# Pass three gathers into a ring of twenty steps, ten dense tiles between the passes, coefficients and biases as bf16 pieces

### What does this kernel compute?

```python
h = jnp.maximum(_layernorm(x), 0.0)
for W, b in ((W1, b1), (W2, b2), (W3, b3)):       # edges plus a loop at every node, no activation between
    h = h @ W
    msg = h[src] * (dinv[src] * dinv[dst])[:, None]
    h = segment_sum(msg, dst) + b
x = x + h
h = jnp.maximum(_layernorm(x), 0.0)
x = x + h @ Wm        # Wm is 256 x 256, zero but for the edges whose ends are both under 256
```

### What was edited?

Pass three's gathers go into a ring of twenty steps (four of `msg`, four each of `hd` and `vout`, three in the histogram's `olo`, five in the room of the weights). Its first step issues twenty steps of gathers, and each later step the one nineteen ahead. Ten dense tiles leave pass two for the stretch between the passes, where there are now fourteen. The three coefficients are split into three bf16 pieces each by five linked VectorE operations a step, and so are the three bias rows, once; 27 pieces are transposed and multiplied in bf16 where there were three in f32.

```diff
+LATE = 10
+DEEP = 20
@@ plan
-            left = DENSE - LEAD - len(steps) - GAP
+            left = DENSE - LEAD - len(steps) - GAP - LATE
...
-            alone(4)
+            alone(LATE + 4)
@@ GpSimd
+            def gather_states(e):
+                k = edge_pass(e)
+                if k == 2:
+                    pool.wait_ge(ps_ready, 2 * e + 2)
+                elif e >= 2 * STEPS + DEEP:
+                    pool.wait_ge(ps_ready, 2 * (e - DEEP) + 8 + 2)
+                else:
+                    pool.wait_ge(ps_ready, 2 * 2 * STEPS + 8)
+                slots = idx_slots if k == 2 else idx_slots3
+                for u in range(2):
+                    gather(gathered(e)[:, u, :], states[0:2 * T, :] if k == 2 else states, slots[:, e % STEPS, u:u + 1],
+                           gather_done(e)[0])
...
-                    pool.wait_ge(ps_ready, 2 * e + 2)
-                    slots = idx_slots if k == 2 else idx_slots3
-                    for u in range(2):
-                        gather(msg[:, p, u, :], states[0:2 * T, :] if k == 2 else states, slots[:, e % STEPS, u:u + 1], v_ld[p])
+                    if k == 2:
+                        gather_states(e)
+                    elif e == 2 * STEPS:
+                        for ahead in range(e, e + DEEP):
+                            gather_states(ahead)
+                    elif e + DEEP - 1 < 3 * STEPS:
+                        gather_states(e + DEEP - 1)
@@ VectorE, every step of pass three
+            def split_alphas(q, done):
+                pieces = al27[:, q, :, 0:27].rearrange("p u (i j k) -> p u i j k", i=3, j=3)
+                def replicated(a):
+                    return a.rearrange("p u (j k) -> p u j k", j=1).broadcast_to([P, 2, 3, 3])
+                dve.wait_ge(al_done, done)
+                v.tensor_copy(pieces[:, :, 0, :, :], replicated(al[:, q, :, 0:3])).then_inc(al_done, 1)
+                dve.wait_ge(al_done, done + 1)
+                v.tensor_tensor(al_rest[:, :, :], al[:, q, :, 0:3], pieces[:, :, 0, 0, :], ALU.subtract).then_inc(al_done, 1)
+                dve.wait_ge(al_done, done + 2)
+                v.tensor_copy(pieces[:, :, 1, :, :], replicated(al_rest[:, :, :])).then_inc(al_done, 1)
+                dve.wait_ge(al_done, done + 3)
+                v.tensor_tensor(al_rest[:, :, :], al_rest[:, :, :], pieces[:, :, 1, 0, :], ALU.subtract).then_inc(al_done, 1)
+                dve.wait_ge(al_done, done + 4)
+                v.tensor_copy(pieces[:, :, 2, :, :], replicated(al_rest[:, :, :])).then_inc(al_done, 1)
...
-                    v.tensor_copy(al[:, q3(e), :, 2], root_all[:, e % STEPS, :])
+                    v.tensor_copy(al[:, q3(e), :, 2], root_all[:, e % STEPS, :]).then_inc(al_done, 1)
+                    split_alphas(q3(e), 6 * (e % STEPS) + 1)
...
-                    v.tensor_copy(aT[0:3, :], tp[1][0:3, 2 * P:4 * P])
+                    v.tensor_copy(aT[0:27, :], tp_al[0:27, :])
@@ VectorE, biases, once
+                link(v.tensor_copy(beta_parts[:, 0, :], whole))
+                link(v.tensor_tensor(beta_rest[:, :], whole, beta_parts[:, 0, :], ALU.subtract))
+                link(v.tensor_copy(beta_parts[:, 1, :], beta_rest[:, :]))
+                link(v.tensor_tensor(beta_rest[:, :], beta_rest[:, :], beta_parts[:, 1, :], ALU.subtract))
+                v.tensor_copy(ident_b[:, :], ident[:, :])
+                v.tensor_copy(beta_parts[:, 2, :], beta_rest[:, :]).then_inc(s_beta, 1)
@@ TensorE, every step of pass three
-                    t.transpose(tp[1][0:3, (2 + u) * P:(3 + u) * P], al[:, q, u, 0:3], ident[:, :])
+                    t.transpose(tp_al[0:27, u * P:(u + 1) * P], al27[:, q, u, 0:27], ident_b[:, :])
...
-                return t.matmul(mm[q][:, u * D:(u + 1) * D], aT[:, u * P:(u + 1) * P], beta3[:, :],
+                return t.matmul(mm[q][:, u * D:(u + 1) * D], aT[:, u * P:(u + 1) * P], beta27[:, :],
                                 start=False, stop=True)
```

More of the change, by code:

```diff
@@ L69, in gnn @@
         own_x = nc.dram_tensor("own_x", (TILES * P, D), F32).ap()
+        beta_rows = nc.dram_tensor("beta_rows", (9, D), BF16).ap()
         cells = nc.dram_tensor("cells", (D * D, 1), F32).ap()
@@ L84, in gnn @@
         below = sb("below", [P, HT])
-        W = [sb(f"W{k}", [P, DC, D]) for k in (1, 2, 3)]
-        WT = [sb(f"WT{k}", [P, DC, D]) for k in (1, 2)]
-        W23 = sb("W23", [P, DC, D])
+        products = sb("products", [P, 6 * DC * D])
+        W1_, W2_, W3_, WT1_, WT2_, W23 = (products[:, k * DC * D:(k + 1) * DC * D].rearrange("p (c n) -> p c n", c=DC) for k in range(6))
+        W, WT = [W1_, W2_, W3_], [WT1_, WT2_]
         W123 = sb("W123", [P, DC, D])
@@ L90, in gnn @@
         beta = sb("beta", [1, 3, D])
-        beta3 = sb("beta3", [P, D])
+        beta27 = sb("beta27", [P, D], BF16)
+        ident_b = sb("ident_b", [P, P], BF16)
         bsum = sb("bsum", [1, 4, D])
@@ L161, in gnn @@
         al = sb("al", [P, 2, 2, 4])
+        al_rest = sb("al_rest", [P, 2, 3])
+        al27 = sb("al27", [P, 2, 2, 28], BF16)
         tT = sb("tT", [P, 2 * DC * P])
-        aT = sb("aT", [P, 2 * P])
+        aT = sb("aT", [P, 2 * P], BF16)
         slot_rows = SLOTS * 2 * R
@@ L168, in gnn @@
         t1 = rows[:, slot_rows:slot_rows + 4 * R].rearrange("p (s u r) -> p s u r", u=2, r=R)
+        spare = olo.rearrange("p j n -> p (j n)").bitcast(F32)
+        spread = osb[0:1, 2:4, :, :].rearrange("p s j d -> p (s j d)")
+        beta_parts = spread[:, 0:9 * D // 2].bitcast(BF16).rearrange("p (i n) -> p i n", i=3)
+        beta_rest = spread[:, 5 * D:8 * D]
         steps_hi = rows[:, 0:RING * (HALF + 2) // 2].bitcast(F16).rearrange("p (j h) -> p j h", j=RING)
@@ L188, in gnn @@
         tp, mm, pse = bank[0:2], bank[2:4], bank[4:8]
+        tp_al = tp[1][:, 2 * P:3 * P].bitcast(BF16)
         s_idx = sem("s_idx")
@@ L197, in gnn @@
         s_rows = sem("s_rows")
+        beta_st = sem("beta_st")
+        beta_ld = sem("beta_ld")
+        al_done = sem("al_done")
         s_table = sem("s_table")
@@ L207, in gnn @@
         v_ld = sems("v_ld", SLOTS)
+        deep_ld = sems("deep_ld", DEEP)
         xd_ld = sems("xd_ld", SLOTS)
@@ L358, in turns, with gathered, gather_done @@
             return e % STEPS // SLOTS
+        def gathered(e):
+            if edge_pass(e) < 3:
+                return msg[:, e % SLOTS, :, :]
+            j = (e - 2 * STEPS) % DEEP
+            if j < 3 * SLOTS:
+                return (msg, hd, vout)[j // SLOTS][:, j % SLOTS, :, :]
+            j -= 3 * SLOTS
+            room, j = (spare, j) if j < 3 else (products, j - 3)
+            return room[:, 2 * R * j:2 * R * (j + 1)].rearrange("p (u r) -> p u r", u=2)
+        def gather_done(e):
+            if edge_pass(e) < 3:
+                return v_ld[e % SLOTS], 32 * uses(STEPS, e)
+            j = e - 2 * STEPS
+            return deep_ld[j % DEEP], 32 * (j // DEEP + 1)
         def uses(first, e):
@@ L517, in _ @@
             pool.memset(bias_rhs[:, :], 0.0).then_inc(s_mem, 1)
-            pool.memset(beta3[:, :], 0.0).then_inc(s_mem, 1)
+            pool.memset(beta27[:, :], 0.0).then_inc(s_mem, 1)
             pool.memset(aT[:, :], 0.0).then_inc(s_mem, 1)
@@ L853, in biases @@
                     link(v.tensor_tensor(bsum[0:1, 2 + k, :], bsum[0:1, 1 + k, :], bparts[0:1, k, :], ALU.subtract))
-                v.tensor_copy(bparts[0:1, 2, :], bsum[0:1, 3, :]).then_inc(s_beta, 1)
+                link(v.tensor_copy(bparts[0:1, 2, :], bsum[0:1, 3, :]))
+                whole = beta[0:1, :, :].rearrange("p k n -> p (k n)")
+                link(v.tensor_copy(beta_parts[:, 0, :], whole))
[4 more added lines that the diff above has]
+                v.tensor_copy(beta_parts[:, 2, :], beta_rest[:, :]).then_inc(s_beta, 1)
             def inner_keys():
@@ L878, in _ @@
                 if g in LEAD_GROUPS:
+                    if LEAD_GROUPS.index(g) == 0:
+                        dve.wait_ge(beta_st, 16)
                     step(NO_EDGES, LEAD_GROUPS.index(g), LEAD_GROUPS.index(g))
@@ L985, in bias_rows @@
                 act.wait_ge(s_const, 6)
+                act.dma_start(beta_rows.rearrange("(a n) d -> a (n d)", a=1), beta_parts.rearrange("p i n -> p (i n)"))\
+                    .then_inc(beta_st, 16)
                 for k in range(3):
-                    act.dma_start(beta3[k:k + 1, :], beta[0:1, k, :]).then_inc(s_rows, 16)
                     for j in range(2):
@@ L997, in copy_row @@
             def copy_row(frm, e, u):
-                a.activation(msg[0:1, e % SLOTS, u, 0:R], frm[0:1, 0:R], ACT.Copy).then_inc(carry_ready, 1)
+                a.activation(gathered(e)[0:1, u, 0:R], frm[0:1, 0:R], ACT.Copy).then_inc(carry_ready, 1)
             def row_ready(e):
                 if edge_pass(e) > 1:
-                    act.wait_ge(v_ld[e % SLOTS], 32 * uses(STEPS, e))
+                    act.wait_ge(*gather_done(e))
                 else:
@@ L1085, in _ @@
                     bias_rows()
```

(11 more changed lines are left out.)

### Where does the old version spend its time?

The page is one execution under the profiler, slowest core; times in us unless marked ns, Lnnn a source line. Parts: engine busy times, 40 slices in busy tenths (PEclk is TensorE's granted clock), DMA queues, the critical chain, the costliest instruction groups (busy, mean ns, idle before and its releaser), DMA issues.

```text
span 1930.9 us, 32188 instructions
## 1 busy us (share of the span) xinstructions
PE 1682.9 (87%) x8504; PEld 1343.3 (70%) x8504; DVE 1549.2 (80%) x5686; ACT 1145.1 (59%) x2662; POOL 1152.0 (60%) x1214
## 2 busy tenths in 40 slices
PE   7987889989989888988899888899988888888886
PEld 4666777777777777776677777777767666766675
DVE  8788999989999999999888888888755555655554
ACT  5656888888888888888566565565622222222221
POOL 4005777777777677774344444444257777777775
PEclk9998999999999999999999999999999999999998
DMA  5236999999999999999799999999766666666664
GB/s 158 77 104 213 331 339 338 331 325 337 352 331 337 333 337 336 335 341 325 263 334 327 321 328 319 331 331 328 264 208 194 204 196 194 198 201 194 195 197 126
DMA packets 212889, 522.87 MB, mean 271 GB/s; under 512 B 40520, under 2 KB 41953, under 8 KB 212582
## 3 DMA queue, kind: packets, MB, share of 16 engines
q1 hardware_dynamic: 144309, 367.78, 55.3%
q0 software_dynamic: 53856, 127.06, 22.5%
q10 hardware_dynamic: 14544, 25.97, 4.2%
HBM read 290.08 MB, written 233.96 MB: 271 GB/s over the span
## 4 chain that ended last, share of the span: by engine, by line
PE 24%; POOL 16%; issue 7%; DMA 2%; DVE 1%; ACT 0%; SPq 0%; POOLq 0%; DVEq 0%; ACTq 0%
PE bank L1185 11%; POOL out L580 8%; POOL msg L533 8%; PE pair L1201 6%; PE bank L1174 3%; DMA msg<-states,idx_slots 2%; PE bank L1181 1%; PE bank L1227 1%; PE bank L1230 1%; PE bank L1215 0%; DMA xin<-in_x 0%; PE bank L1220 0%; PE bank L1218 0%; DVE rows L798 0%; DMA rows<-states 0%
## 5 line engine op out<-in xcount | busy, mean ns | idle before, releaser
L1185 PE MATMUL bank<-W,hT 128*128 128x256 f32 x3136 | 745.6, 381 | 0.0
L1185 PEld LDWEIGHTS bank<-W,hT 128*128 128x128 f32 x3136 | 599.3, 191 | 87.0 <-issue 0.3
L533 POOL DMA_INDIRECT msg<-states,idx_slots x396 | 382.1, 965 | 366.5 <-PE pair L1201 208.5
L533 POOL DMA_INDIRECT xe<-in_x,idx_ends_sb x396 | 376.3, 950 | 121.4 <-issue 114.9
L998 ACT ACTIVATE msg<-pair 1x258 f32<-1x258 f32 x591 | 218.7, 370 | 385.3 <-DMA msg<-states,idx_slots 191.4
L1201 PE MATMUL pair<-msg,S 128*128 128x258 f32 x1188 | 371.0, 394 | 52.2 <-issue 44.8
L533 POOL DMA_INDIRECT vv<-node_table,idx_tab x198 | 187.8, 949 | 208.3 <-DMA node_table<-tab 123.5
L1201 PEld LDWEIGHTS pair<-msg,S 128*128 128x128 f32 x1188 | 205.6, 192 | 120.9 <-issue 97.2
L636 DVE TENSOR_TENSOR osb<-bank,xin 128x512 f32<-128x512 f32 x392 | 269.4, 687 | 23.1 <-PE bank L1185 21.3
L648 DVE BATCH_NORM_STATS2 st<-xin 128x6 f32<-128x256 f32 x784 | 274.1, 412 | 7.6 <-DMA xin<-in_x 7.5
L1174 PE MATMUL bank<-ident,xn 128*128 128x128 f32 x1568 | 210.4, 277 | 74.5 <-ACT xn L1014 74.5
(11 more groups left out here) (157 smaller groups left out, 1881.6 us busy)
## 6 DMA issues: line engine op xcount, KB each, us to landing
xin<-in_x SPq DMA_DIRECT2D x196, 512.0 KB
out<-osb SPq DMA_DIRECT2D x196, 512.0 KB
states<-vout SPq DMA_DIRECT2D x198, 258.0 KB, 4.9
rows<-states SPq DMA_DIRECT2D x198, 258.0 KB
states<-msg SPq DMA_DIRECT2D x99, 258.0 KB, 7.7
own_x<-xe ACTq DMA_DIRECT2D x99, 256.0 KB
xe<-own_x SPq DMA_DIRECT2D x99, 256.0 KB, 3.4
xe<-in_x,idx_ends_sb POOLq DMA_INDIRECT x396
```

Of the source, the lines that this page charges most:

```text
L533: pool.indirect_dma_start(out=to, out_offset=None, in_=table, in_offset=bass.IndirectOffsetOnAxis(ap=index, axis=0), bounds_check=bound, o ...
L1185: last = t.matmul(mm[k][:, j * D:(j + 1) * D], hT[:, d % 2, k, o:o + P], W123[:, c, :], start=False, stop=j == 1 and c == DC - 1)
```

### How long did it take before?

| | |
|---|---|
| time, median of 3 runs | 1929.29 us (1928.2 to 1933.02) |
| the profiled execution | 1932.64 us, its span 1930.9 us |
| busy: PE, VectorE, ScalarE, GpSimd | 1682.9, 1549.2, 1145.1, 1152.0 us |
| 1300 to 1350 us (pass two): PE, VectorE, GpSimd busy; DMA share | 45.67, 43.02, 21.50 of 50 us; 0.96 |
| 1500 to 1700 us (pass three): PE, VectorE, GpSimd busy; DMA share | 168.73, 118.07, 153.04 of 200 us; 0.63 |

### What did the forecast say?

GpSimd's queue was taken to bound the kernel from about 1418 us to the end. Sum: 1929.3 - 2 + 4 + 2 + 3 + 1 = about 1937, less perhaps 3 of slack: 1934 us, range 1908 to 1950.

### Did it help?

Run time went up by 1.8%.

The changed kernel took 1967.11 us (median of 4 runs, 1965.3 to 1969.11) against 1930.41 us for the kernel before: ratio 1.0183, 95% interval 1.0168 to 1.0199, 36.7 us slower. The profiled execution spans 1967.4 us.

A forecast was written before the change was run, and what follows sets the result against it.

The forecast's parts named there:

- The step that failed: Ten late tiles: the same TensorE matmuls in either place, +0 to +4 us, entered in the sum as +2.
- GpSimd as the bound of most of pass three, 5.17 us a step: From about 1418 us to the end GpSimd's queue sets the pace: two scatters 2.61 us, two gathers 2.56 us a step.
- Most of the gathers' 51 us doesn't reach the end: Pass three: nearly 80 steps keep 5.17 us; only the last 20 or so, without gathers, can run at another engine's pace.
- VectorE takes that gain back at 5.05 us a step: Last twenty steps of pass three: VectorE's 4.11 us plus about 1.1 for the split, less 0.15; gain 2 us.
- Pass three as a whole: Two terms: the last twenty steps gain 2 us, and the last few, before at about 4.1 us, lose some 4.
- The start of pass three, 1 us: The start of pass three lengthens by one split, 1 us.
- Slack hides 3 us: Slack between the engines hides perhaps 3 us of the sum of about 1937 us.
- Splitting the biases, 3 us: Early in the kernel, where VectorE is busy, splitting the biases adds about 3 us.
- The other side of the prediction: Split hides in VectorE's waits, step near 4.2 us, tiles cost nothing: about 1910 us; faster by over 0.3% given 0.28.

### Why was the prediction wrong, and where it was right?

**The main cause** is the place of the ten tiles. By the marks of the two traces they account for 22.9 of the 36.7 us, and moving them alone, with nothing else changed, made the kernel 21.1 us slower. In pass two TensorE has holes: a step without a tile takes 2.43 us, 1.08 us of it idle while ScalarE copies the carried row, and a step with one 5.63 us. A tile costs 3.20 us there and 4.76 us where TensorE runs tile behind tile without a gap. The ten saved 29.9 us in pass two and took 48.8 us behind it when they alone were moved, 52.8 us with the ring's forty gathers beside them. Loads of tiles stand on the chain there in each case: one of 5.4 us in the kernel before, two of 5.7 and 6.0 us with the tiles alone moved, four of 6.2 to 6.6 us with the ring.

**The second cause** is the split of the coefficients, which kept the ring from paying for the tiles. With the ring and the moved tiles and without the split, pass three took 21.7 us less than before and the kernel 1.0030 of the time before; with the split pass three took 3.8 us more, and the kernel 1.0183. The costs don't simply add: with the ring and the split kept, the ten tiles put back into pass two save only some 10 us (1.0134), because twenty steps of gathers then stand ahead of the first scatter. So, taken out of the changed kernel alone, the split gives back more than the tiles; put into the kernel before alone, the tiles cost more, 21.1 us against 9.7.

**The step that failed**, as the prediction put it: the ten tiles "cost TensorE the same matmuls" in either place, "+0 to +4 us". The matmuls are the same; what they displace isn't. The prediction counted TensorE's work, and in pass two the measure is the chain, in which part of that work runs in time that passes anyway. The trace of before had both kinds of step. Its chain in pass two, a step with a tile from 1326.11 us and one without from 1331.74 us:

```profile
1326.11 0.87 PE bank L1174 x8
...
1331.74 0.57 issue
1332.31 0.67 PE pair L1201 x2
1332.98 0.51 issue
1333.50 0.67 PE pair L1201 x2
1334.17 0.87 PE bank L1174 x8
```

These are the same 5.63 and 2.43 us, and 3.20 against 4.76 us gives 16 us for ten tiles before any drain or load wait. With some 22 us in place of the 2 that the sum had, it comes to about 1954 us, out of the range of 1908 to 1950.

**GpSimd as the bound of most of pass three, 5.17 us a step.** Right. With the ring and without the split, a step took 5.20 us in the mean while GpSimd had gathers to issue, and 4.11 us when it had none. In the changed kernel too GpSimd's queue was full until the last gather, at 5.24 us a step (5.19 before); the second scatter of a pair took 1.06 us there and 1.00 before.

**Most of the gathers' 51 us doesn't reach the end, because they alternate with scatters and only the last twenty steps can gain.** Right: with the ring and without the split, pass three was 21.7 us shorter, about twenty steps of 4.11 in place of 5.19 us.

**VectorE takes that gain back at 5.05 us a step.** It does, at 5.04 us once GpSimd had no gathers left, but in part by luck. The prediction read 4.11 us as VectorE's own step and added the split to it. In that step VectorE waits 1.00 us for TensorE's transposes, and with the ring and without the split TensorE has no idle time in such steps (50 of 50 us, VectorE 37.4): 4.11 us is TensorE's step. How long VectorE's would be without the split no run shows. The split itself was sized well: from the last copy of coefficients to the update 1.15 us with it in those steps and 0.07 without, so 1.08 us, where the forecast had 1.1 (its six links at 0.20 us make 1.2).

**Pass three as a whole** came out 3.8 us longer, where the terms of the sum were -2 and +4. The split made it 5.6 us longer by itself (506.6 us with the split and without the ring), and with the ring it hid some 20 us that the ring had to give. With the split taken out the kernel was at 1.0030 of before, with it at 1.0183, so it costs some 30 us in all, of which pass three shows 25.5. While GpSimd issued gathers, VectorE's step was longer than forecast, 5.17 to 5.25 us; the last section shows where its copies wait.

**The start of pass three, 1 us.** The stretch up to its first result rows grew by 0.4 us.

**Slack hides 3 us.** None was seen.

**Splitting the biases, 3 us.** A copy that follows those operations on VectorE came 5.1 us later (39.8 to 44.9 us). With the split and neither the ring nor the moved tiles, the first dense tile's add came 6.2 us later (66.6 to 72.8 us), but pass two began at 943.6 us, where the kernel before has 943.1, so there it didn't reach pass two. The changed kernel began pass two 6.7 us late. That, and 2.8 us behind the last result rows, have no cause shown.

**The other side of the prediction,** the split hidden in VectorE's waits, didn't come: the split lies between the coefficients' copies and the update that the next transposes wait for, and its links are on the chain.

### What carries over to other kernels?

Price a piece of work by what a step of the chain takes with it and without it, in each of the two places, not by its busy time: 4.76 us of matmuls cost 3.20 us in one place and 5 us in the other. Before taking work off the engine that sets the pace, find the pace of the next one, on the engine that has no idle time in such a step, and see what the same change adds to the others: here 1.08 us of small linked operations on VectorE undid 21.7 us of prefetching. A prefetch into a queue that is busy throughout pays only where the queue's other work ends later than its own, so count the steps at the end of the queue that have none of it left.

### What did the runs show of the hardware that wasn't expected?

A copy of two floats a partition on VectorE (L854, in every step of pass three of the changed kernel) took 0.42 us in the median while GpSimd issued gathers and scatters, and 0.15 us in each of ten later steps in which GpSimd had only scatters and waits. All 74 copies of over 0.3 us end within 0.02 us of the end of a GpSimd instruction: one starts at 1609.35 us and takes 0.42, and GpSimd's instruction runs from 1608.72 for 1.07 us. The step of VectorE was 5.25 us there and 5.04 us later; the next operation waits for the copy, so most of the difference is on the chain (the copy stands there with 0.35 and 0.08 us). But the short copies lie inside a GpSimd instruction too (timelines of the changed kernel, GpSimd and VectorE):

```profile
1901.04 0.97 POOL L630 DMA_INDIRECT out<-osb,idx_out  x1 [2.80 <-DVE osb L794]
...
1901.29 0.15 DVE L854 COPY al<-root_all 128x2 f32<-128x2 f32 x1
```

What tells them apart is when they begin. In the traces of the kernel before, the changed kernel and the four experiments, the 135 such copies that began 0.11 to 0.52 us into an indirect DMA of GpSimd took at most 0.17 us, and the 275 that began 0.53 to 0.76 us into one lasted until it ended, to 0.02 us. The casts to bf16 in the same step stayed at 0.18 us in the median. What holds the copies was not tried by itself. The Trainium skill, in "SBUF — State Buffer", section "SBUF: two separate sides", says that VectorE and GpSimd share a pair of ports under an exclusive lock, which the one that starts first holds for its whole instruction. The same page says that the lock concerns VectorE instructions of certain kinds, among them f32 copies within the SBUF. The copies that last until GpSimd's end agree with a lock; the 135 short ones, inside a GpSimd instruction that began before them, do not agree with one held for the whole of it, and the measurement decides.
